# First gate products wait part by part, weight rests stand earlier, and the last sum signals by halves

## The chip, the cores and the metric

The kernel runs on all 8 cores of one Trainium2 chip. Two cores share one of the 4 batch elements: each computes the first two blocks for all 1024 tokens of its element and the last two for its own 512. The time is device microseconds of the slowest core.

## The reference, cut to what matters

```python
x = x + attn_a(layernorm(x))      # attention without softmax, folded into one 128x128 matrix
x = x + ffn(layernorm(x))         # f1: 1024 tokens
x = x + attn_b(layernorm(x))      # softmax attention, 16 heads
x = x + ffn(layernorm(x))         # f2: the core's own 512 tokens

def ffn(x):                       # x: tokens x 128
    scores = x @ Wg.T             # 8 experts
    topk_scores, topk_idx = top_k(scores, 2)
    gate = silu(einsum('td,ehd->teh', x, W1))      # h = 352
    up = einsum('td,ehd->teh', x, W2)
    y = einsum('teh,edh->ted', gate * up, W3)
    w = einsum('tke,tk->te', one_hot(topk_idx), topk_scores)
    return einsum('te,ted->td', w, y)              # only the two chosen experts count
```

## The kernel before

Four stages run one after another with a barrier between them: `attention_a`, `feed_forward` (f1, T = 8 tiles of 128 tokens), `softmax_attention`, `feed_forward` (f2, T = 4). The change lies in `feed_forward` alone, so it acts twice.

`feed_forward` sorts the (token, expert) items by expert into pieces of up to 128 rows, one expert each: S = 2T + 7, that is 23 pieces in f1 and 15 in f2. TensorE (PE) turns the normed tokens and computes the scores; VectorE (DVE) picks the best two and computes each item's place; two one-hot products on PE then make two tables: the row that stands at each place (`p_table`, L826, copied to `x_index` at L739) and, later, the weights and tokens (`p_weight`, L830, copied at L750 to L752). Between them DVE works out which expert owns each piece and writes it to `piece` (L748). GpSimd (POOL) gathers the rows of each piece from HBM by an indirect DMA (L605), six pieces ahead, the later ones each after a `silu_done`; the gathers rotate over seven semaphores `gathered`.

The piece loop runs over `STEPS`, -2 to FULL + 9, and every engine writes its own part of a step j in a fixed order:

- PE: the gate and up products of piece j (L848), six matmuls of 352 columns: high x by high w, high x by low w, low x by high w, each for gate and up; the load of the next expert's number (`load_expert`, L836); the turn of hidden piece j - 1 (L860, three transposes); the turn of the rows of piece j + 2 (L864); the down products of piece j - 2 (L875); from step 10 on the sum products of output tile j - 10 (L885, four matmuls: high and low part of y, each for two halves of the tokens). At the end PE turns the sum back (L892).
- ScalarE (ACT): silu into `hid` (L638), the copy of both turns into `turned` (L643), the high part of x (L646, `x_high`), the high part of y (L652, `high_done`).
- DVE: `hid` times up (L770), the low part of x (L775, `x_low`), the weighted accumulation into `both` (L781), the low part of y (L787, `low_done`), the one-hot `spread` (L763).

High and low parts are how a fp32 product is made of fp32r products: `x_parts` holds an x and its rest. For the weights, `w_high` is made in the stage before; the rests (`split_weights`, L675, in place over `w_in`) are made by DVE in f1, expert by expert in three batches (`W_PARTS = (0, 3, 4, E)`), and counted by `w_low`. f2 finds them made.

Before the loop PE runs a few warming matmuls (`keep_warm`, L146). After it both halves of the sum are copied out of PSUM (`p_sum`), one by ACT (L654) and one by DVE (L790), both after `summed` has counted all FULL = 2T tiles; PE turns them back, and DVE adds them to x (L793) and, in f1, starts the statistics of the next norm. In f2 SyncE (SP) stores each half after its add.

The two places where PE waits in this code:

```python
                    if first and j == 0:
                        pe.wait_ge(w_low, E)
                    pe.wait_ge(x_low, j + 1)
...
                    pe.wait_ge(spread_done, added + 1)
                    pe.wait_ge(low_done, added + 1)
```

Of the kernel before, what the change touches and what calls it, by code (L numbers as in the profile page):

```python
# [16 lines left out]
P = 128  # L17
# [427 lines left out]
def feed_forward(nc, c, padded, tag, T, norm, next_norm=None, out=None):  # L445
# [27 lines left out]
    SUMS = 2  # L473
    STEPS = range(-XT_LEAD, FULL + SUM_LAG)
    with ExitStack() as ctx:
# [191 lines left out]
        def _(dve):  # L667
# [80 lines left out]
            nc.vector.tensor_copy(piece[:], whose[:]).then_inc(piece_ready, 1)  # L748
            dve.wait_ge(weight_table_ready, 1)
# [4 lines left out]
            if first:  # L754
                split_weights(2)
# [33 lines left out]
            dve.wait_ge(summed, FULL)  # L789
# [12 lines left out]
        def _(pe):  # L802
# [34 lines left out]

            experts = {}
            for j in STEPS:
                if 0 <= j < S:  # L840
                    if first and j == 0:
                        pe.wait_ge(w_low, E)
                    pe.wait_ge(x_low, j + 1)
                    if j >= 2:
                        pe.wait_ge(mult_done, j - 1)
                    for m, (x_part, w_part) in enumerate(((0, 0), (0, 1), (1, 0))):
                        for n, bank_of in enumerate((p_gate, p_up)):
                            last = nc.tensor.matmul(bank_of[j % 2][:, 0:HID], x_parts[j % 3][:, x_part, :],  # L848
                                                    w_parts[w_part][:, bass.ds(experts[j], 1), n, :].rearrange("p a h -> p (a h)"),
                                                    start=m == 0, stop=m == 2)  # L850
                    last.then_inc(both_ready, 1)
                    if j + 1 < S:
                        load_expert(j + 1)
                hidden, x = turns(j)
                if (hidden or x) and j > STEPS[0]:
                    pe.wait_ge(turn_copied, turned_at(j - 1))
# [4 lines left out]
                if x:  # L861
                    nxt = j + XT_LEAD
                    pe.wait_ge(gathered[nxt % len(gathered)], 16 * (nxt // len(gathered) + 1))
                    last = nc.tensor.transpose(p_turn[:, HID_PAD:HID_PAD + P], x_slot[:, nxt, :], c.ident)  # L864
                if hidden or x:
                    last.then_inc(turn_ready, 1)
                if j == -1:
                    load_expert(0)
# [11 lines left out]
                if 0 <= added < FULL:  # L880
                    pe.wait_ge(spread_done, added + 1)
                    pe.wait_ge(low_done, added + 1)
                    for n in range(2):
                        for m in range(SUMS):
# [3 lines left out]
                    last.then_inc(summed, 1)  # L888
# [660 lines left out]
```

## Time and profile before

| what | us |
|---|---|
| median of 3 runs, lowest and highest | 323.69, 323.32 to 338.02 |
| the profiled execution's own time | 324.58 |
| its span on the slowest core (7), and on the fastest (4) | 322.8, 318.6 |
| PE busy in the span | 289.0 (90%) |
| DVE busy | 210.2 (65%) |
| ACT busy | 184.1 (57%) |
| POOL busy | 56.1 (17%) |
| first feed-forward stage on core 7, from its first memset to its last add of x | 28.55 to 123.9 |
| second feed-forward stage on core 7, to the end | 259.3 to 322.8 |

The span runs from the first to the last instruction of a core; the execution's own time is what the device reports and includes what lies around the span. Busy times are of one execution. In the rows below, the number in square brackets at a line's end is the idle time of that engine before it and what ended it. The granted clock is in shares of full speed: 1.00 is the 2.4 GHz level of PE and 0.50 the 1.2 GHz level. PEld is PE's weight load, which overlaps its matmuls.

### The profile page before, as it was taken

The page shows a single profiled execution, that of the slowest core. Times are in us where ns is not written, and L with a number is a line of the kernel's source. Part 1 is how long each engine was busy: PE and PEld are TensorE (multiplying, and loading weights), DVE is VectorE, ACT ScalarE, POOL GpSimd, SP SyncE. Part 2 cuts the span into 40 slices and gives each one's busy share as a digit, 9 for nine tenths or more (in the row PEclk, how much of TensorE's full clock was granted, in tenths as well). Part 3 has the DMA queues.
Part 4 walks back from the last instruction along what each step waited for, and adds up shares of the span by engine and source line. Part 5 has one row for each costly group of instructions (what it writes and reads, how often), then busy time and mean ns, then how long its engine had stood idle before and what let it go on. Part 6 is the DMA issues. An engine that isn't in the chain of part 4 may idle for free. (4 is left out here: it accounts for less than half of the span.)

```text
span 322.8 us, 5868 instructions; the slowest of 8 cores (318.6 to 322.8 us)
## 1 busy us (share of the span) xinstructions
PE 289.0 (90%) x1900; PEld 216.6 (67%) x1900; DVE 210.2 (65%) x579; ACT 184.1 (57%) x370; POOL 56.1 (17%) x73
## 2 busy tenths in 40 slices
PE   8788897799999983987999999999999887789994
PEld 3465395699999962544666667676766443789993
DVE  3658965357666646698978788888850455235763
ACT  2147973556555434597575867666678340256651
POOL 0400036344220001045010103000000004624000
PEclk9979555999999996999999999999999957679998
DMA  7992002111000000003000200300000000753000
GB/s 163 313 331 87 2 14 43 35 27 33 24 18 3 0 0 2 0 1 67 2 0 2 65 2 2 66 2 0 3 0 3 2 33 24 35 32 29 7 2 33
DMA packets 4126, 12.16 MB, mean 38 GB/s; under 512 B 1057, under 2 KB 1698, under 8 KB 3842
## 3 DMA queue, kind: packets, MB, share of 16 engines
q1 hardware_dynamic: 2882, 9.30, 10.0%
q0 software_dynamic: 1216, 2.49, 6.7%
q8 instruction: 17, 0.28, 0.4%
q14 instruction: 11, 0.09, 0.1%
HBM read 9.16 MB, written 1.05 MB: 32 GB/s over the span
## 5 line engine op out<-in xcount | busy, mean ns | idle before, releaser
L1202 DVE TENSOR_REDUCE s_row_max<-s_bank 128x1 f32<-128x512 f32 x128 | 80.6, 684 | 13.9 <-PE s_bank L1331 13.8
L1141 ACT ACTIVATE s_prob<-s_bank 128x512 f32<-128x512 f32 x128 | 69.0, 608 | 30.4 <-PE s_bank L1359 29.8
L1359 PE MATMUL s_bank<-s_q_st,k_pad 128*128 128x256 f32 x256 | 55.2, 304 | 0.8 <-ACT s_whole L1128 0.6
L1359 PEld LDWEIGHTS s_bank<-s_q_st,k_pad 128*128 128x128 f32 x256 | 42.9, 189 | 18.1 <-ACT s_prob L1141 9.3
L1331 PE MATMUL s_bank<-k_pad,s_q_st 128*128 128x512 f32 x128 | 52.4, 422 | 2.0 <-DVE s_row_max L1202 1.5
L605 POOL DMA_INDIRECT f_x_slot<-x_rows,f_x_index x38 | 36.8, 969 | 80.6 <-DVE f_x_index L739 41.6
L848 PE MATMUL f_bank<-w_high,f_x_parts 128*128 x152 | 41.5, 358 | 1.8 <-DVE f_x_parts L775 1.4
L643 ACT ACTIVATE f_turned<-f_bank 128x512 f32<-128x512 f32 (+2 forms) x44 | 23.7, 538 | 20.1 <-PE f_bank L864 13.4
L1372 PE MATMUL s_bank<-s_prob,v_all 128*32 128x256 f32 x512 | 34.3, 385 | 0.4 <-ACT s_prob L1141 0.4
L638 ACT ACTIVATE hid<-f_bank 128x352 f32<-128x352 f32 x38 | 17.6, 462 | 28.4 <-PE f_bank L848 27.0
L875 PE MATMUL f_bank<-w_out,f_turned 128*128 x228 | 32.7, 281 | 0.4 <-DVE both L781 0.3
L770 DVE TENSOR_TENSOR hid<-hid,f_bank 128x352 f32<-128x352 f32 x38 | 19.8, 522 | 18.9 <-ACT hid L638 12.0
L848 PEld LDWEIGHTS f_bank<-w_high,f_x_parts 128*128 128x128 f32 x152 | 28.0, 206 | 3.6 <-issue 2.4
L875 PEld LDWEIGHTS f_bank<-w_out,f_turned 128*128 128x128 f32 x228 | 29.1, 195 | 1.4 <-issue 1.4
L1331 PEld LDWEIGHTS s_bank<-k_pad,s_q_st 128*128 128x128 f32 x128 | 23.8, 188 | 7.2 <-DVE s_row_max L1202 4.6
L885 PE MATMUL f_bank<-f_spread,f_y_parts 128*128 128x512 f32 (+1 forms) x96 | 24.5, 377 | 1.4 <-DVE f_y_parts L787 1.4
L775 DVE TENSOR_TENSOR f_x_parts<-f_turned,f_x_parts 128x128 fp32r<-128x128 f32 x38 | 11.0, 292 | 21.0 <-ACT f_x_parts L646 21.0
L860 PE MATMUL f_bank<-pack_first,hid 128*128 128x128 f32 x114 | 19.5, 282 | 4.6 <-ACT f_turned L643 4.6
L1372 PEld LDWEIGHTS s_bank<-s_prob,v_all 128*32 128x32 f32 x512 | 13.3, 109 | 13.5 <-issue 4.5
L848 PE MATMUL f_bank<-w_in,f_x_parts 128*128 x76 | 19.7, 342 | 0.0
L860 PEld LDWEIGHTS f_bank<-pack_first,hid 128*128 128x128 f32 x114 | 14.7, 145 | 6.3 <-ACT f_turned L643 5.2
L652 ACT ACTIVATE f_y_parts<-both 128x128 fp32r<-128x128 f32 x24 | 7.5, 311 | 17.5 <-DVE both L781 10.6
(165 smaller groups left out, 391.6 us busy)
## 6 DMA issues: line engine op xcount, KB each, us to landing
w_in<-in_w_in SPq DMA_DIRECT2D x2, 1408.0 KB, 13.6
w_out<-in_w_out SPq DMA_DIRECT2D x2, 768.0 KB
k_pad<-s_k_st SPq DMA_DIRECT2D x12, 128.0 KB, 2.4
pack_b<-in_pack_b SPq DMA_DIRECT2D x1, 777.0 KB
f_x_slot<-x_rows,f_x_index POOLq DMA_INDIRECT x38
x<-in_x SPq DMA_DIRECT2D x2, 256.0 KB, 4.5
x_rows<-both SPq DMA_DIRECT2D x2, 256.0 KB, 3.2
pack_first<-in_pack_first SPq DMA_DIRECT2D x1, 320.0 KB, 4.3
```

What stands on the lines that cost most here:

```text
L605: nc.gpsimd.indirect_dma_start(x_slot[:, j, :], None, x_rows, bass.IndirectOffsetOnAxis(ap=x_index[:, j:j + 1].bitcast(U32), axis=0)).then ...
L643: nc.scalar.activation(turned[j % 3][:, at], p_turn[:, at], ACT.Copy).then_inc(turn_copied, 1)
L770: nc.vector.tensor_tensor(h, h, p_up[j % 2][:, 0:HID], ALU.mult).then_inc(mult_done, 1)
L848: last = nc.tensor.matmul(bank_of[j % 2][:, 0:HID], x_parts[j % 3][:, x_part, :], w_parts[w_part][:, bass.ds(experts[j], 1), n, :].rearran ...
L860: last = nc.tensor.transpose(p_turn[:, n * P:(n + 1) * P], hid[(j - HID_LAG) % HID_RING][:, n * P:(n + 1) * P], c.ident)
L875: last = nc.tensor.matmul(p_y, turned[(done + HID_LAG) % 3][:, n * P:(n + 1) * P], c.w_out[:, bass.ds(experts[done], 1), n, :].rearrange(" ...
L885: last = nc.tensor.matmul(p_sum[m], y_parts[added % SUM_RING][:, n, :], spread[added % SUM_RING][:, m * SUM_COLS:(m + 1) * SUM_COLS], star ...
L1141: nc.scalar.activation(prob[n % (2 * GH)][:].rearrange("p a q -> p (a q)"), e_bank(n)[:], ACT.Exp, scale=SCALE).then_inc(exp_done, 1)
L1202: nc.vector.reduce_max(row_max[u % 2][:, t, h, half:half + 1], p_s[n % RING][:], AX_X).then_inc(max_done, 1)
L1331: nc.tensor.matmul(p_s[n % RING][:], q_st[g][:, at + t * P:at + (t + 1) * P], k_pad[g % 2][h][:, half * HALF:(half + 1) * HALF], start=Tru ...
L1359: last = nc.tensor.matmul(e_bank(n)[:, a * UQ:(a + 1) * UQ], k_pad[g % 2][h][:, first:first + P], q_st[g][:, at:at + UQ], start=True, stop ...
L1372: last = nc.tensor.matmul(p_o[STRIP * h:STRIP * (h + 1), 0:UQ], v_all[:, blk, g * GH + h, :], prob[pair % 2 * GH + h][:, a, :], start=blk ...
```

## The change

1. **First gate, part by part.** The product of piece j waits for the high part of x (`x_high`) at its start and for the low part (`x_low`) only before the last two of its six matmuls. At j = 0 the wait for all weight rests moves behind the first two matmuls, and there, between the first and the second pair, PE turns the rows of piece 1 (`turn_x(1)`), which before stood in step -1. `load_expert(0)` moves from step -1 to ahead of the loop.
2. **Weight rests earlier.** In f1 the third batch of `split_weights` (experts 4 to 7) moves ahead of DVE's wait for the weight table.
3. **The sums.** A sum's first two matmuls wait for the high part of y alone and the other two for the low part. The last sum increments `summed` after each of its last two matmuls: ACT's copy of half 0 starts at FULL and DVE's copy of half 1 at FULL + 1.

Core of the diff:

```diff
             nc.vector.tensor_copy(piece[:], whose[:]).then_inc(piece_ready, 1)
+            if first:
+                split_weights(2)
             dve.wait_ge(weight_table_ready, 1)
...
             dve.wait_ge(weight_at_ready, 1)
-            if first:
-                split_weights(2)
...
-            dve.wait_ge(summed, FULL)
+            dve.wait_ge(summed, FULL + 1)
             nc.vector.tensor_copy(y_sum[1][:], sum_half(1)).then_inc(sum_copied[1], 1)
...
+            def turn_x(nxt):
+                pe.wait_ge(gathered[nxt % len(gathered)], 16 * (nxt // len(gathered) + 1))
+                return nc.tensor.transpose(p_turn[:, HID_PAD:HID_PAD + P], x_slot[:, nxt, :], c.ident)
+
             experts = {}
+            load_expert(0)
             for j in STEPS:
                 if 0 <= j < S:
-                    if first and j == 0:
-                        pe.wait_ge(w_low, E)
-                    pe.wait_ge(x_low, j + 1)
+                    pe.wait_ge(x_high, j + 1)
                     if j >= 2:
                         pe.wait_ge(mult_done, j - 1)
                     for m, (x_part, w_part) in enumerate(((0, 0), (0, 1), (1, 0))):
+                        if j == 0 and m == 1:
+                            pe.wait_ge(turn_copied, 1)
+                            turn_x(1).then_inc(turn_ready, 1)
+                            if first:
+                                pe.wait_ge(w_low, E)
+                        if m == 2:
+                            pe.wait_ge(x_low, j + 1)
...
                 hidden, x = turns(j)
+                if j == -1:
+                    continue
...
                 if x:
-                    nxt = j + XT_LEAD
-                    pe.wait_ge(gathered[nxt % len(gathered)], 16 * (nxt // len(gathered) + 1))
-                    last = nc.tensor.transpose(p_turn[:, HID_PAD:HID_PAD + P], x_slot[:, nxt, :], c.ident)
+                    last = turn_x(j + XT_LEAD)
...
-                if j == -1:
-                    load_expert(0)
...
                     pe.wait_ge(spread_done, added + 1)
-                    pe.wait_ge(low_done, added + 1)
+                    pe.wait_ge(high_done, added + 1)
                     for n in range(2):
+                        if n:
+                            pe.wait_ge(low_done, added + 1)
                         for m in range(SUMS):
...
-                    last.then_inc(summed, 1)
+                            if n and (m == SUMS - 1 or added == FULL - 1):
+                                last.then_inc(summed, 1)
```

PE at the start of f1's piece loop, before (L864 is the turn of rows, L836 the load of an expert's number, L848 gate and up products):

```order
L146 MATMUL f_bank<-pack_first 128x512
L864 MATMUL f_bank<-pack_first,f_x_slot 128x128 [waits f1_gathered0,f1_piece_ready]
L864 MATMUL f_bank<-pack_first,f_x_slot 128x128 [waits f1_gathered1,f1_turn_copied]
L836 TENSOR_LOAD f_piece
L836 ISA x2
L848 ISA [waits f1_x_low,f1_w_low]
L848 MATMUL f_bank<-w_high,f_x_parts 128x352
L848 ISA
L848 MATMUL f_bank<-w_high,f_x_parts 128x352
L848 REGISTER_ALU
L848 MATMUL f_bank<-w_in,f_x_parts 128x352
```

The same place of PE in the changed kernel (its L840 is the turn of rows, its L858 the gate and up products):

```order
L836 TENSOR_LOAD f_piece [waits f1_piece_ready]
L836 ISA x2
L840 MATMUL f_bank<-pack_first,f_x_slot 128x128 [waits f1_gathered0]
L858 ISA [waits f1_x_high]
L858 MATMUL f_bank<-w_high,f_x_parts 128x352
L858 ISA
L858 MATMUL f_bank<-w_high,f_x_parts 128x352
L840 MATMUL f_bank<-pack_first,f_x_slot 128x128 [waits f1_gathered1,f1_turn_copied]
L858 REGISTER_ALU [waits f1_w_low]
L858 MATMUL f_bank<-w_in,f_x_parts 128x352
```

The second turn moved behind the first pair, the expert's load ahead of the first turn, and the waits for the low part and the rests behind the pair.

DVE between the piece table and the loop of f1, difference (L675 are the rests; L752 to L754 of the changed kernel are the copies of the weight table, L750 to L752 before):

```order
 L748 CAST f_piece<-f_whose 1x46
-L750 COPY f_token_at<-f_bank 128x16
-L751 COPY f_weight_at<-f_bank 128x24
-L752 TENSOR_TENSOR f_weight_at<-f_weight_at,f_bank 128x24
 L675 TENSOR_TENSOR w_in<-w_in,w_high 128x704 x4
+L752 COPY f_token_at<-f_bank 128x16
+L753 COPY f_weight_at<-f_bank 128x24
+L754 TENSOR_TENSOR f_weight_at<-f_weight_at,f_bank 128x24
```

The four rests stand ahead of the three copies.

PE at the last sum of f2, before (L885 the sum products, L892 the turn back):

```order
L885 MATMUL f_bank<-f_spread,f_y_parts 128x256 [waits f2_low_done,f2_spread_done]
L885 MATMUL f_bank<-f_spread,f_y_parts 128x256 x3
L892 MATMUL f_bank<-pack_first,f_x_slot 128x128 [waits f2_sum_copied0]
L892 MATMUL f_bank<-pack_first,f_x_slot 128x128
L892 MATMUL f_bank<-pack_first,f_x_slot 128x128 [waits f2_sum_copied1]
```

And in the changed kernel (L895 the sum products, L903 the turn back):

```order
L895 MATMUL f_bank<-f_spread,f_y_parts 128x256 [waits f2_high_done,f2_spread_done]
L895 MATMUL f_bank<-f_spread,f_y_parts 128x256
L895 MATMUL f_bank<-f_spread,f_y_parts 128x256 [waits f2_low_done]
L895 MATMUL f_bank<-f_spread,f_y_parts 128x256
L903 MATMUL f_bank<-pack_first,f_x_slot 128x128 [waits f2_sum_copied0]
```

The wait for the low part moved behind the first pair.

## Rows read from the trace of the kernel before

**Rows 1.** Span and mean granted clock of the last core.

```profile
core 7: 322.8 us, clock 0.913
```

**Rows 2.** Timeline, core 7, f1's first gate; start us, us, engine, line, operation.

```profile
47.66 0.17 DVE L750 COPY f_token_at<-f_bank 128x16 f32<-128x16 f32 x1 [2.03 <-issue]
...
48.17 3.33 DVE L675 TENSOR_TENSOR w_in<-w_in,w_high 128x704 fp32r<-128x704 f32 x4
51.43 0.48 DVE L775 TENSOR_TENSOR f_x_parts<-f_turned,f_x_parts 128x128 fp32r<-128x128 f32 x2
...
50.05 0.31 ACT L646 ACTIVATE f_x_parts<-f_turned 128x128 fp32r<-128x128 f32 x1
...
51.99 0.95 PE L848 MATMUL f_bank<-w_high,f_x_parts 128*128 x2 [1.44 <-DVE f_x_parts L775]
52.73 0.79 PE L848 MATMUL f_bank<-w_in,f_x_parts 128*128 x2
53.32 0.79 PE L848 MATMUL f_bank<-w_high,f_x_parts 128*128 x2
53.91 0.41 PE L864 MATMUL f_bank<-pack_first,f_x_slot 128*128 128x128 f32 x1
53.98 0.94 PE L848 MATMUL f_bank<-w_high,f_x_parts 128*128 x2
```

**Rows 3.** Chain that ended last, one loop step of f2; start us, us, what.

```profile
289.93 0.11 PE f_bank L864
290.04 0.68 PE f_bank L875 x6
290.72 0.96 PE f_bank L848 x6
```

**Rows 4.** Timeline, core 7, f2's first gate.

```profile
272.49 0.45 PE L864 MATMUL f_bank<-pack_first,f_x_slot 128*128 128x128 f32 x1 [0.56 <-DMA f_x_slot<-x_rows,f_x_index]
...
273.29 0.31 ACT L646 ACTIVATE f_x_parts<-f_turned 128x128 fp32r<-128x128 f32 x1
...
274.32 0.45 PE L864 MATMUL f_bank<-pack_first,f_x_slot 128*128 128x128 f32 x1 [1.38 <-DMA f_x_slot<-x_rows,f_x_index]
...
275.12 0.95 PE L848 MATMUL f_bank<-w_high,f_x_parts 128*128 x2 [0.36 <-issue]
...
276.46 0.79 PE L848 MATMUL f_bank<-w_high,f_x_parts 128*128 x2
```

**Rows 5.** The fourth gather of f2 on core 1: instruction, landing, turn.

```profile
L605 POOL DMA_INDIRECT f_x_slot<-x_rows,f_x_index x1: 944/944/944, 274.6 to 274.6; - x1
...
DMA to landing us min/median/max: 6.9/6.9/6.9
...
281.58 0.34 PE L864 MATMUL f_bank<-pack_first,f_x_slot 128*128 128x128 f32 x1
```

**Rows 6.** Timeline, core 7, end of f1.

```profile
118.07 0.29 DVE L787 TENSOR_TENSOR f_y_parts<-both,f_y_parts 128x128 fp32r<-128x128 f32 x1 [0.38 <-ACT f_y_parts L652]
...
118.51 1.17 PE L885 MATMUL f_bank<-f_spread,f_y_parts 128*128 128x512 f32 x4 [0.45 <-DVE f_y_parts L787]
...
119.71 0.60 ACT L654 ACTIVATE f_x_slot<-f_bank 128x512 f32<-128x512 f32 x1 [1.67 <-PE f_bank L885]
...
121.06 0.69 DVE L793 TENSOR_TENSOR x<-x,f_bank 128x512 f32<-128x512 f32 x1 [0.65 <-PE f_bank L892]
```

**Rows 7.** Timeline, core 7, end of f2.

```profile
318.07 0.71 PE L885 MATMUL f_bank<-f_spread,f_y_parts 128*128 128x256 f32 x4 [0.90 <-DVE f_y_parts L787]
318.82 0.38 ACT L654 ACTIVATE f_x_slot<-f_bank 128x256 f32<-128x256 f32 x1 [1.22 <-PE f_bank L885]
```

**Rows 8.** Timeline, core 7, POOL: f1's fifth gather.

```profile
50.20 1.33 POOL L605 DMA_INDIRECT f_x_slot<-x_rows,f_x_index  x1 [0.27 <-issue]
```

**Rows 9.** Windows, core 7: us, busy of each engine, PEclk, DMA share, GB/s.

```profile
275.00:280.00 5.00, 4.88 (x18) 4.74 (x19) 1.09 (x3) 1.33 (x5) 3.59 (x4) 0.50 0.92 43
```

**Rows 10.** Timeline, core 7, ACT, in f2's second step.

```profile
283.04 0.60 ACT L643 ACTIVATE f_turned<-f_bank 128x512 f32<-128x512 f32 x1 [2.50 <-remote]
```

## The prediction

> **What bounds the kernel now.** I read four views, in this order. The spans of the cores come first, because the time is that of the slowest core: that is core 7, at 322.8 us, 4.2 behind the fastest [rows 1]. Then the timeline of the first feed-forward stage at its first gate product, engine by engine [rows 2]. Then the chain of waits, which in the second feed-forward stage is an unbroken run of PE work, and the same place of that stage in the timeline [rows 3, 4]. Last the landing of the gathers [rows 5] and the two stage ends [rows 6, 7].
>
> The reader should see in them that once a piece loop runs, PE is never idle: a step is three hid turns, one x turn, six down products and six gate products back to back. A PE gain before the loop is therefore kept to the end of the stage, unless a gather is late. The change touches three such places, twice each.
>
> In the first stage the first gate pair starts at 51.99, 0.08 after the low x parts end (51.43 + 0.48 = 51.91) [rows 2]. These low parts were ready to be made at 50.36, where ACT's high part ends (50.05 + 0.31), but DVE was inside the four weight rests, 48.17 to 51.50. Ahead of the weight table's copies DVE sat idle for 2.03 us.
>
> **First gate, first stage (f1, 23 pieces).** After the change DVE does the four rests straight after the piece table, where its idle time began: 47.66 - 2.03 = 45.63, plus 3.33, ends at 48.96. The copies of the weight table (0.5 us, L750 to L752, from 47.66 to the rests at 48.17) end at 49.5. The first low part is then made at 50.4 and DVE is no bound by 0.9 us. PE now waits for the high part alone: start 50.36 + 0.08 = 50.44 instead of 51.99, 1.55 us sooner.
>
> Against that stands the turn of the second rows, now inside the group. A gate group takes 53.32 + 0.79 - 51.99 = 2.12 us at this clock. The turn's cost there I take from the next step, where a turn (53.91) stands between two groups: the next pair starts 0.07 after it (53.98). I suppose that this pair takes a first pair's time again, 52.73 - 51.99 = 0.74, against the 0.59 of the pair at 53.32. That makes 0.07 + 0.15, about 0.21 us. Gain 1.55 - 0.21 = **1.3 us**. The second group needs the second high part: its turn now stands at 50.44 + 0.74 = 51.2, copy and high part are through 1.1 later, 52.3 (as 272.49 to 273.60 in [rows 4]), while the first group ends at 52.8; so it is not late, and neither is its low part 0.3 later. The load of the first expert number moves ahead of the first turn, where PE still runs two warming products; it costs nothing there.
>
> **First gate, second stage (f2, 15 pieces).** No rests here. The high part ends at 273.29 + 0.31 = 273.60, the pair can start 0.08 later, at 273.68, and the turn follow at 274.42 (0.74 later); its rows landed just before 274.32, as the DMA wait ahead of that turn shows [rows 4]. Then the last four products: 0.07 + 0.73 + 0.79, end at 276.01, where before the group ended at 276.46 + 0.79 = 277.25. Gain 1.24. It is the same if the second gather is late, since then the pair (0.74) and the 0.36 of issue between turn and gate (the expert load, now earlier) are still out of the way: about 1.1 to 1.2.
>
> What is late next is a gather. On core 1 the fourth gather was issued at 274.6, landed 6.9 later, 281.5, and its turn, the fourth, ran at 281.58 [rows 5]: that core has no slack at all and would give the whole 1.2 back. The bounds are 0 and 1.24; the two slowest cores are not core 1, but their gathers come from the same memory, so I take the middle, **0.6 us**.
>
> The Trainium skill, "DMA: Bandwidth & Descriptors" (Anatomy of one DMA, SWDGE path), fits such a DMA as 2.0 us plus its bytes over 436 thousand per us, by which a gather of 64 KB would land in 2.15 us and never bind here. By that page's fit alone the term would be 1.24 and the time 0.6 lower. The 6.9 us of core 1 is against it, and I go by the row.
>
> **Last sum.** In the first stage DVE's low part runs 118.07 to 118.36 and the four sum products 118.51 to 119.68; both copies start at 119.71 [rows 6]. Now the two high products run while DVE still makes the low part (high part ready where DVE starts, 118.04), and after it only two are left. The first of them ends one product after 118.51; the six gate products of 352 columns take 0.96 in the loop, 0.16 each, so starts of 512 columns lie about 0.23 apart, and one of the four (1.17) takes 1.17 - 3 x 0.23 = 0.48. It ends at 118.99 and signals ACT, which copies from 119.02 instead of 119.71. DVE's copy starts 0.23 later and is through (0.69, as the add of that size) before the turned-back sum arrives. The add at 121.06, which heads the norm of the next stage, moves by **0.7 us**. In the second stage the products have half the columns: 0.71 for four, starts 0.12 apart, so one takes 0.36 and ACT starts 0.03 behind it, at 318.46 instead of 318.82 [rows 7]. Add and store of the output move with it: **0.35 us**.
>
> **Waits in the loops.** Each gate group now waits twice (high, then low parts), each sum too: 23 + 15 gates and 16 + 8 sums, 62 waits more. Queued behind them is all of PE's work, and ACT and DVE wait for that. They are met long before in the loop. A turn whose wait for its gather is met takes 0.11 in the chain, no more than one of the six down products behind it (0.68) [rows 3]: so I price a met wait at 0, bounds 0 and 0.1 (about one such turn).
>
> **The rests beside the gathers.** They now run beside the first three gathers instead of later ones. A gather on POOL takes 0.94 us [rows 5], the one that lay at the end of the rests 1.33 [rows 8]. I take 0, since the second turn now stands behind the first pair and the third behind the first group, a cover of 0.74 us and of 2.1; the worst is three times 0.39, 1.2 us.
>
> The Trainium skill's page "SBUF — State Buffer" (SBUF: two separate sides) has an exclusive port pair of DVE and GpSimd: certain DVE operations lock the descriptor writing of such DMAs out until they end. For two-input operations like these rests its section "Who interferes with whom" has only GpSimd's reads blocked. By the first rule each gather would wait for a rest of 0.83, by the second none; the row's 0.39 lies between.
>
> **Sum.** 1.3 + 0.7 + 0.6 + 0.35 = 2.95 us. The profiled execution took 324.58 us, 1.8 of them around its span. It becomes 321.6. It lay 0.9 above the median of the three runs (323.69), and the median is what is compared: 323.69 - 2.95 = **320.7 us**.
>
> **Rivals.**
> - *The gathers take the second stage's gain.* For it: core 1 above. Against: the cores that set the time show no such turn. 323.69 - 2.35: 321.3 us.
> - *No gather is late on the slow cores.* Then the second stage gives its whole 1.24 and the sum is 3.59: 320.1 us. For it: on core 7 both turns of [rows 4] follow their DMA at once, and later rows of the chain are PE work alone. Against it: core 1. (This is the case of the Trainium skill's fit above.)
> - *The clock rises earlier.* PE's granted clock is 0.50 (the 1.2 GHz level) from 275 to 280, though PE is busy for 4.88 us of it [rows 9]; before, it had waited for gathers. The first gate of f1 runs at the same pace. With the pair moved into that waiting it may rise one gate group sooner: such a group takes 2.12 there and 0.96 in the loop, so 1.16 in each stage, 2.3 at best. I take 1.5: 319.2 us. Against it: in the second stage a hole before the turn remains.
> - *The rests slow the gathers.* The price of 1.2 above falls on the first stage's 1.3: 321.9 us.
> - *Met waits cost PE.* This is the one that ends slower. A wait in the middle of a group keeps PE from having the next weights loaded: 62 times 0.1 is 6.2, less 2.95: 326.9 us. It decides from 2.95 / 62 = 0.048 us per wait. Against it stands the turn of 0.11 that carries one.
> - *The last core is another one.* Core 7 lost 2.5 us to a wait of ACT that only it shows [rows 10]. Should such a stall fall on the last core more heavily than in the runs before, the gain vanishes in it: 323.7 us.
>
> **How the numbers follow.** Forecast 0.47, gathers take it 0.15, no gather late 0.12, clock 0.08, rests 0.07, waits 0.04, another core 0.07. The range reaches down to the clock's case and up past the rests' case by the 0.9 that the profiled execution lay over the median: 319.0 to 322.8; it leaves out the waits and the other core. A measurement of this kernel tells about 2% from no change, 6.5 us; no likely case reaches 317.2 or 330.2. Faster by over 2%: 0.02; within: 0.96; slower: 0.02 (waits at over 0.15 each).
>
> **What would show it.** Right: in the first stage a gate pair near 50.4 with a turn between it and the other four, first silu about 1.3 sooner after the first turn; the four rests before the weight table's copies; sum products in twos, the first add of x 0.7 sooner after the last low part; the loop's 0.11, 0.68 and 0.96 us unchanged. Wrong: a step longer than before (waits), turns in the second stage that follow a DMA wait (gathers), gathers of over 1.3 us on POOL (rests), a granted clock that rises at another distance from the first gate.

## The result and the profile after

The changed kernel took 328.16 us (median of 4 runs, 326.46 to 336.92), the kernel before 323.86 us beside it (median of 4). The ratio is 1.0121, 95% interval 1.0068 to 1.0173. On another chip (run c1 below) it was 1.0050, 1.0013 to 1.0087. So the change is slower, by 0.5 to 1.2%. The forecast was 320.7, with a range to 322.8. It is wrong in sign.

The spans of the cores show where to look, those of the changed kernel first, the two dies of the kernel before under them:

```profile
core 0: 317.2 us, clock 0.925
core 1: 314.4 us, clock 0.929
core 2: 321.1 us, clock 0.917
core 3: 314.4 us, clock 0.919
core 4: 322.1 us, clock 0.913
core 5: 322.6 us, clock 0.917
core 6: 320.8 us, clock 0.930
core 7: 324.7 us, clock 0.909
die 0 (median of its cores): 315.8 us, clock 0.922
die 1 (median of its cores): 322.3 us, clock 0.915
```

```profile
die 0 (median of its cores): 319.7 us, clock 0.913
die 1 (median of its cores): 321.0 us, clock 0.917
```

A chip has two dies, of cores 0 to 3 and 4 to 7. In these two executions die 0 gained 3.9 us, more than was forecast, and die 1 lost 1.3. The slowest core is what counts, and it is on die 1.

The timeline of core 7 in the first stage (f1), answering to [rows 2] and [rows 8]:

```profile
46.13 0.18 DVE L739 CAST f_x_index<-f_bank 128x24 int32<-128x24 f32 x1
...
47.60 3.28 DVE L675 TENSOR_TENSOR w_in<-w_in,w_high 128x704 fp32r<-128x704 f32 x4
48.60 3.11 POOL L605 DMA_INDIRECT f_x_slot<-x_rows,f_x_index  x1 [0.27 <-issue]
...
52.54 0.95 PE L858 MATMUL f_bank<-w_high,f_x_parts 128*128 x2 [0.79 <-ACT f_x_parts L646]
...
53.93 0.45 PE L840 MATMUL f_bank<-pack_first,f_x_slot 128*128 128x128 f32 x1 [0.44 <-DMA f_x_slot<-x_rows,f_x_index]
...
55.59 0.46 ACT L638 ACTIVATE hid<-f_bank 128x352 f32<-128x352 f32 x1 [0.57 <-issue]
...
57.55 0.27 PE L840 MATMUL f_bank<-pack_first,f_x_slot 128*128 128x128 f32 x1
...
58.31 0.49 PE L858 MATMUL f_bank<-w_high,f_x_parts 128*128 x2
...
59.92 0.60 ACT L643 ACTIVATE f_turned<-f_bank 128x512 f32<-128x512 f32 x1 [2.03 <-remote]
60.57 0.55 PE L872 MATMUL f_bank<-pack_first,hid 128*128 128x128 f32 x3 [1.77 <-issue]
```

Two things stand in it that the forecast did not have.

First, the second gather takes 3.11 us on POOL, beside the four rests. In [rows 5] such a gather took 0.94. Its rows land late, the turn inside the first group waits for them (53.93), and the first silu starts 55.59 - 46.13 = 9.46 us after the index copy. In the kernel before it started 54.15 - 44.09 = 10.06 after it:

```profile
44.09 0.18 DVE L739 CAST f_x_index<-f_bank 128x24 int32<-128x24 f32 x1
...
54.15 0.46 ACT L638 ACTIVATE hid<-f_bank 128x352 f32<-128x352 f32 x1 [2.95 <-PE f_bank L848]
```

The gain is 0.6, not 1.3. All eight cores of the changed kernel have the held gather (3.07 to 3.11).

Second, the x turn of 57.55 ended at 57.82, and its copy on ACT, which had been waiting 2.03 us, starts only at 59.92, 2.1 later. PE ran on to the end of its gate group (58.80) and stood for 1.77. In the second stage (f2) the chain that ended last holds the same:

```profile
282.70 2.46 another core or an unknown queue
285.17 0.02 issue
285.19 0.61 ACT f_turned L643
```

I call this a late signal: the work is in the records as done, and its semaphore is posted 0.4 to 5.2 us later (all runs). In the semaphore records of the trace, PE's signals of that time are then posted one after the other, some 0.075 us apart. Among PE, ACT, DVE and POOL only PE's are late, and only around the first gate groups of a stage. Summed over a core (signals that are late together are added), the four cores of die 1 have about 13, 8, 13 and 11 us of it; in the kernel before 4, 1, 2 and 10; die 0 has none in either. These sums are rough: on that die some 15 of PE's signals a core stand in no record, so which work a late record belongs to is partly inferred. It is the wait of [rows 10], which the forecast took for an accident.

What the late signals cost is seen without them, in the time from the first to the sixth silu (five loop steps), mean of four cores. On die 0 it is 9.6 us in f1 and 9.8 in f2 before, 10.3 and 11.0 changed; on die 1 it is 10.7 and 11.5 before, 13.4 and 13.1 changed. So the dies of the changed kernel, 5.7 us apart in the mean of their spans, are 5.2 apart in these ten steps alone.

Part of that is the clock. Where PE stood idle for a late signal, its granted clock could fall back to the 1.2 GHz level for a while behind it, as on core 4 of the changed kernel (in the rows: us, busy of each engine, PEclk, DMA share, GB/s; a gate group takes 2.12 us at 0.50 and 0.96 in the loop):

```profile
280.00:283.00 3.00, 0.86 (x6) 0.57 (x4) 0.00 (x0) 0.20 (x1) 0.94 (x1) 1.00 1.15 42
283.50:286.00 2.50, 2.50 (x12) 2.50 (x13) 1.11 (x3) 1.50 (x4) 0.94 (x1) 0.50 0.31 21
287.00:290.00 3.00, 3.00 (x26) 2.96 (x25) 1.24 (x4) 2.00 (x5) 0.94 (x1) 1.00 1.01 25
```

Core 7 has the same in f2, core 6 in f1 and core 4 in both stages. The two cores of die 1 whose clock fell in f2 took 14.8 and 14.7 us for its five steps, the two others, whose late signals are also shorter, 11.4 and 11.6.

f2's first gate, answering to [rows 4]:

```profile
277.46 0.45 PE L840 MATMUL f_bank<-pack_first,f_x_slot 128*128 128x128 f32 x1 [0.71 <-DMA f_x_slot<-x_rows,f_x_index]
...
279.12 0.46 ACT L638 ACTIVATE hid<-f_bank 128x352 f32<-128x352 f32 x1 [0.56 <-PE f_bank L858]
```

From the second turn to the first silu it is 1.66 us. Before it was 277.29 - 274.32 = 2.97, by the next row and [rows 4]. But on this core the second turn itself came 6.5 us after the index copy, where it had come 5.5 after it, as its rows landed later. From the index copy to the first silu the core gained only 0.3 (8.4 to 8.1).

```profile
277.29 0.46 ACT L638 ACTIVATE hid<-f_bank 128x352 f32<-128x352 f32 x1 [1.87 <-PE f_bank L848]
```

The end of f1, answering to [rows 6], from the last low part to the first add of x: 2.43 us, where it was 121.06 - 118.07 = 2.99.

```profile
120.79 0.29 DVE L787 TENSOR_TENSOR f_y_parts<-both,f_y_parts 128x128 fp32r<-128x128 f32 x1 [0.38 <-ACT f_y_parts L652]
...
123.22 0.69 DVE L793 TENSOR_TENSOR x<-x,f_bank 128x512 f32<-128x512 f32 x1 [0.41 <-PE f_bank L903]
```

A number for a die below is the mean over its four cores of each core's median span over all runs, where a core that ran at a granted clock under 0.885 is left out of its run; where too few undisturbed runs were left there is no ratio.

### The profile page after: what moved, and what is told of

It reads as the page before. It is cut to its first block and busy times, and to the rows that moved or that the text cites. A ratio compares the mean times of both kernels' runs of the same rounds, so it can differ in the third digit from the quotient of the medians.

```text
span 324.7 us, 5865 instructions; the slowest of 8 cores (314.4 to 324.7 us)
## 1 busy us (share of the span) xinstructions
PE 290.6 (90%) x1900; PEld 217.1 (67%) x1900; DVE 210.5 (65%) x579; ACT 184.0 (57%) x370; POOL 57.6 (18%) x73
## 3 DMA queue, kind: packets, MB, share of 16 engines
HBM read 9.16 MB, written 1.05 MB: 31 GB/s over the span
## 5 line engine op out<-in xcount | busy, mean ns | idle before, releaser
L605 POOL DMA_INDIRECT f_x_slot<-x_rows,f_x_index x38 | 38.5, 1014 | 80.5 <-DVE f_x_index L739 42.6
L858 PE MATMUL f_bank<-w_high,f_x_parts 128*128 x152 | 41.5, 358 | 1.6 <-ACT f_x_parts L646 1.6
L858 PEld LDWEIGHTS f_bank<-w_high,f_x_parts 128*128 128x128 f32 x152 | 28.1, 207 | 4.1 <-issue 2.9
L775 DVE TENSOR_TENSOR f_x_parts<-f_turned,f_x_parts 128x128 fp32r<-128x128 f32 x38 | 11.1, 293 | 25.2 <-ACT f_x_parts L646 24.5
L895 PE MATMUL f_bank<-f_spread,f_y_parts 128*128 128x512 f32 (+1 forms) x96 | 24.5, 377 | 0.7 <-ACT f_y_parts L652 0.6
L1383 PEld LDWEIGHTS s_bank<-s_prob,v_all 128*32 128x32 f32 x512 | 13.4, 109 | 13.6 <-issue 4.5
L858 PE MATMUL f_bank<-w_in,f_x_parts 128*128 x76 | 20.2, 349 | 0.0
L652 ACT ACTIVATE f_y_parts<-both 128x128 fp32r<-128x128 f32 x24 | 7.5, 311 | 17.7 <-DVE both L781 11.4
```

What stands on the lines that cost most here:

```text
L605: nc.gpsimd.indirect_dma_start(x_slot[:, j, :], None, x_rows, bass.IndirectOffsetOnAxis(ap=x_index[:, j:j + 1].bitcast(U32), axis=0)).then ...
L895: last = nc.tensor.matmul(p_sum[m], y_parts[added % SUM_RING][:, n, :], spread[added % SUM_RING][:, m * SUM_COLS:(m + 1) * SUM_COLS], star ...
L1383: last = nc.tensor.matmul(p_o[STRIP * h:STRIP * (h + 1), 0:UQ], v_all[:, blk, g * GH + h, :], prob[pair % 2 * GH + h][:, a, :], start=blk ...
```

## The experiments

"Late die" in the table is the one that has late signals on that chip (die 1 for the two kernels above and for c1 to c4, die 0 for the others), "other" the other one. Ratios are to the kernel before on the same chip; the column before them has its two dies in the same order. Redrawing the runs at random gives such a die's number a standard error of 0.2 to 0.8 us (the larger where few runs were left), so that a difference of under about 1 us between two rows is not settled.

| run | what | late die | other die | same chip, before | ratio (95%) |
|---|---|---|---|---|---|
| e1 | gate and sum, rests late | 321.0 | 316.3 | 320.4 / 319.1 | 0.9998 (0.9949 to 1.0047) |
| e2 | rests alone | 322.8 | 319.6 | 320.4 / 319.1 | 1.0103 (1.0026 to 1.0181) |
| e3 | sum alone | 319.6 | 317.4 | 320.4 / 319.1 | none; 321.8 and 323.2 us |
| e4 | rests and sum | 322.1 | 317.8 | 320.4 / 319.1 | 1.0046 (1.0009 to 1.0084) |
| g1 | changed, 4 gathers ahead | 315.6 | 315.8 | 320.8 / 318.9 | none; 320.5 us |
| g2 | changed, 80 loads on SyncE | 325.9 | 317.1 | 320.8 / 318.9 | none |
| g3 | changed, 10 transfers on SyncE | 322.8 | 317.4 | 320.8 / 318.9 | none |
| g4 | changed, first group starts late | 323.7 | 316.6 | 320.8 / 318.9 | 1.0029 (0.9913 to 1.0145) |
| c1 | changed, again | 323.1 | 317.2 | 321.0 / 319.9 | 1.0050 (1.0013 to 1.0087) |
| c2 | g1 with the 80 loads | 317.9 | 316.8 | 321.0 / 319.9 | 0.9928 (0.9901 to 0.9956) |
| c3 | e1 with 4 ahead | 315.6 | 315.3 | 321.0 / 319.9 | 0.9892 (0.9847 to 0.9936) |
| c4 | before with 4 ahead | 319.3 | 319.1 | 321.0 / 319.9 | 0.9971 (0.9939 to 1.0002) |
| k1 | before with the 80 loads | 323.1 | 319.9 | 321.1 / 319.8 | 1.0048 (1.0016 to 1.0081) |
| k2 | e1 with 3 ahead | 317.6 | 319.1 | 321.1 / 319.8 | none; 322.9 and 322.9 us |
| k3 | e1 with 5 ahead | 316.4 | 315.8 | 321.1 / 319.8 | 0.9866 (0.9811 to 0.9922) |
| k4 | g1 again | 316.9 | 316.6 | 321.1 / 319.8 | 0.9905 (0.9859 to 0.9951) |
| m1 | changed, rests two and two, 5 ahead | 317.3 | 316.5 | 321.0 / 320.0 | 0.9873 (0.9823 to 0.9923) |
| n1 | as m1, 4 ahead | 315.6 | 315.8 | 321.1 / 319.2 | 0.9854 (0.9808 to 0.9900) |

**The parts one by one.** e1 moves split_weights(2) of the changed kernel back behind the weight table's copies; e2 moves only it in the kernel before; e3 has only this:

```diff
-                    pe.wait_ge(low_done, added + 1)
+                    pe.wait_ge(high_done, added + 1)
                     for n in range(2):
+                        if n:
+                            pe.wait_ge(low_done, added + 1)
...
-                    last.then_inc(summed, 1)
+                            if n and (m == SUMS - 1 or added == FULL - 1):
+                                last.then_inc(summed, 1)
```

e4 is the changed kernel with its loop over gates as before.

> The changed kernel with the four rests back behind the weight table's copies; the other two parts stay. Theory A (rests hold the second gather back on POOL for 3.1 us instead of 0.94): the second gather takes about 0.9 to 1.6 again, the second turn comes some 2 us earlier, and the time falls 1 to 1.5 us below the changed kernel's 328.2, to about 327. Theory B (PE's signals on cores 4 to 7 are held up for 2 to 5 us in the first steps after the first gate, because the gates of the first steps now follow each other with less idle time): the first gate is again bound by the low parts, but the split gate group stays; the stalls stay too, and the time stays at 327 to 328. Rival C (the prediction's own view, the rests cost nothing): first gate 1.3 later, so 329.5. By the prediction's terms this kernel has 0.35 + 0.7 + 0.6 of gain, 322.

> The kernel before with only the four rests moved ahead of the weight table's wait. Theory A (rests hold the second gather back): the first gate starts some 0.9 us earlier at most (low part no longer late, but the second turn, which then comes ahead of the first gate, waits for the second gather); that turn lands 2 us late, so the first gate is no earlier or is later: 324 to 326. Theory B (signals): the order on PE is that of before, so few stalls: 323 to 324.5. Prediction's view: 1.5 us sooner, 322.2.

> The kernel before with only the last sum changed (high products ahead of the low part's wait, signals by halves). By the prediction's terms 0.7 + 0.35 = 1.05 us less than before: 322.8. If waits in the middle of a group cost PE 0.1 each: 24 waits, 2.4 more, 325.2. Theory B says nothing against it: the two ends lie far from the first steps, stalls as before.

> The changed kernel with the first gate's waits and turn undone, so rests and sums alone. Theory A: like the rests alone less the 1.05 us of the sums, 323 to 325. Theory B (what made the change slower sits in the gate's part): near or below before, 322.5 to 324.5, and signals of PE on cores 4 to 7 late by 10 us less in all than in the changed kernel. If neither holds and the sums cost: 326 or more.

On the other die each part can be read by itself. The sum gives 1.7 (e3), against a forecast of 1.05. The gate gives 1.1 more (e1 below e3). The rests cost 0.5 (e2), which is within the error. On the late die the gate costs 1.4 (e1 above e3), and the rests 2.4 (e2) or 2.5 (e4 above e3). Theory A was right that the early rests hold the second gather. B was wrong to expect few late signals in e2 and e4: their profiled runs have 1.5 to 8.3 us summed on each core of that die. Of the rests' 2.4 in e2, 1.0 to 1.2 is a first silu that comes later, and that is on both dies of its profiled run (11.3 and 11.1 us after the index copy, 10.1 before). The gather of e2, core 4:

```profile
44.30 3.28 DVE L675 TENSOR_TENSOR w_in<-w_in,w_high 128x704 fp32r<-128x704 f32 x4
45.33 3.07 POOL L605 DMA_INDIRECT f_x_slot<-x_rows,f_x_index  x1 [0.30 <-issue]
48.70 0.95 POOL L605 DMA_INDIRECT f_x_slot<-x_rows,f_x_index  x1 [0.30 <-issue]
```

and with late rests (e1, core 4):

```profile
43.44 0.18 DVE L739 CAST f_x_index<-f_bank 128x24 int32<-128x24 f32 x1
...
45.94 0.94 POOL L605 DMA_INDIRECT f_x_slot<-x_rows,f_x_index  x1 [0.31 <-issue]
47.19 0.94 POOL L605 DMA_INDIRECT f_x_slot<-x_rows,f_x_index  x1 [0.30 <-issue]
...
52.51 0.47 ACT L638 ACTIVATE hid<-f_bank 128x352 f32<-128x352 f32 x1 [0.84 <-PE f_bank L858]
```

The first silu is 9.07 us after the index copy there (10.0 before): the gate's order alone is worth 0.9.

**What makes signals late.** g1 has AHEAD = 4 for 6. g2 adds to SyncE, behind its stores of the table (g3 in its place ten dma_start of 128 rows of 512 B to an unused tile):

```diff
+            sp.wait_ge(piece_ready, 1)
+            for j in range(10):
+                if j > 2:
+                    sp.wait_ge(silu_done, j - 2)
+                for n in range(8):
+                    sp.value_load(piece[0:1, 1, n:n + 1], min_val=0, max_val=FULL - 1)
```

g4 waits for the first low part and the rests at the head of the first group.

> The changed kernel with 4 gathers ahead instead of 6, so that after index and table are ready 5 gathers follow each other at once instead of 7, and the rest come one in a step. Theory D (the gathers' burst, at 1.25 us each, holds up PE's signals on one die): the late signals of the first steps get less by half or more, the medians of the two dies come within 2 us of each other (5.9 in the changed kernel), and the time falls 2 to 4 us. Theory R (the recording of instructions holds PE's signals up; a gather leaves few such records): no change between the dies. Cost on the undisturbed die: 0 if a gather lands within 4 us, up to 3 if 5 to 7.

> The changed kernel with 80 loads of a number from SBUF on SyncE (24 at once after the piece table, then 8 in each of 7 steps), which move next to no data and change no order elsewhere. Theory R (what one die can record of its instructions and signals is full in the first steps, and PE's signals queue behind it): more late signals on the disturbed die, 3 us or more longer there, nothing on the other die. Theory D (gathers): no change on either die, within 1 us.

> The changed kernel with ten more transfers on SyncE's queue in each feed-forward stage, each of 128 rows of 512 B from the same memory as the gathers, one after the other from the index on. Theory D: more late signals on the disturbed die, 3 us or more longer there, and gathers that land later on both. Theory R: the transfers bring few instructions, so at most 1 us more between the dies.

> The changed kernel whose first gate group waits for the low part (and the weight rests) at its start again; the turn of the second rows stays inside it. Theory B (the dense start is what makes signals late): the first gate starts some 1 us later, and the late signals go back to those of the kernel before, time 325 to 326. If signals are late just as before the edit, the density of the start is not the cause and it is 1 us slower still: 329.

With 4 ahead the late die came down to 315.6, level with the other: 0 to 2.7 us of late signals a core instead of 8 to 13 in the changed kernel. g4's late start did not bring it down (323.7, against 323.1 for the changed kernel in c1): theory B fell. g3's ten transfers changed nothing that shows (322.8), so more bytes and landings alone are not it. g2's loads, which move no data to speak of, put the late die at 325.9 (10 to 17 us summed on each core) and left the other at 317.1.

> The changed kernel as it is, so that it stands beside the others on one chip. Both theories: one die undisturbed with medians of its cores near 316.5 to 317, the other near 323; time about 326 to 328, some 1% above before.

> The changed kernel with 4 gathers ahead and with the 80 loads of a number on SyncE. Theory R (late signals come from more instructions, signals and landings in a short time than one die can pass on, whoever makes them): late signals come back on the disturbed die, which gets 2 us or more longer than with 4 gathers ahead alone (315.6). Theory D (only the gathers' transfers do it): stays within 1 us of 315.6.

> First gate and last sum changed, rests in their old place, 4 gathers ahead. If the rests cost 1 us or more in the first stage by holding the second gather up, the medians of all cores lie 0.3 to 1 us below the changed kernel with 4 ahead (315.7); if the rests' early place is worth its gain once the stalls are gone, 0.5 above it. Time 319.5 to 321, 1% below before.

> The kernel before with only 4 gathers ahead. Late signals of before are few (1 to 3 us on the disturbed die); they go, and the die comes down 1.5 us: time 322 to 323, medians near 318.7 on both dies. If 4 ahead itself is what gains (gathers that land sooner in the second stage), both dies fall by 2 us or more, to 317, and then the change's own parts are worth less than e1 showed.

c3 against c4, both all but free of late signals, is what gate and sum are worth: 3.8 us on the mean core. c4 shows that 4 ahead alone is not the gain (0.3%). In c2 the loads gave back 1.0 to 2.3 us on the late die (against k4 and g1), 0.2 to 1.0 on the other, which looks like theory R. k1 has the loads as the one edit to the kernel before, with k2 to k4 beside it:

> The kernel before with the 80 loads of a number on SyncE, nothing else. Theory R (instructions and signals of whatever engine fill what one die can pass on): late signals of PE appear on the disturbed die where before had few, its median core gets 2 us or more longer, about 323, the other die stays within 0.5 us. Theory D (only gathers): both dies as before, 319 to 321.

> First gate and last sum changed, rests in their old place, 3 gathers ahead. No late signals. A gather is then issued about 1.5 steps (3 us) before its turn, and lands after 2.5 to 4 us: turns in the first stage wait up to 1 us each for a while; I expect the median core at 316 to 318, above the 315.5 with 4 ahead. If it is 315.5 or less, gathers land sooner when fewer are under way.

> As before it, with 5 gathers ahead. Between: with 6 ahead the disturbed die lay 4.7 us above the other (321.0 and 316.3), with 4 ahead 0.3. If late signals come from the length of the burst alone, about half: the disturbed die at 317.5 to 319, the other at 316.

> The changed kernel, all three parts, with 4 gathers ahead, once more, for a chip with the others. Against the same without the rests' move (k2, k3, and 315.5 before): if the early rests hold the second gather up by 2 us and the second turn waits for it, median core 0.2 to 0.7 us above; if their place gains what was predicted (0.3 or more of low parts that are ready sooner), below.

k1: the late die 2.0 us longer, the other 0.1; a row for each in its profiled run:

```profile
die 0 (median of its cores): 325.2 us, clock 0.913
die 1 (median of its cores): 319.7 us, clock 0.912
```

By the time alone this looks as if the loads made PE's signals late. The trace says otherwise. SyncE also stores the output, behind its loads. On core 0, of the late die, the add of the last sum and the store:

```profile
320.82 0.75 DVE L799 TENSOR_TENSOR x<-x,f_bank 128x256 f32<-128x256 f32 x2 [0.49 <-PE f_bank L898]
323.33 0.82 SPq L605 DMA_DIRECT2D out<-x  x2
```

and on core 4, of the other:

```profile
314.66 0.75 DVE L799 TENSOR_TENSOR x<-x,f_bank 128x256 f32<-128x256 f32 x2 [0.49 <-PE f_bank L898]
315.11 0.82 SPq L605 DMA_DIRECT2D out<-x  x2
```

The last load of core 0 started at 322.8, after the adds, and the store went out 2.5 us behind the first of them instead of 0.45. From the last silu to the end the late die takes 12.8 us (mean of its cores) instead of 10.5, the other 10.5 as before. That is 2.3, all of k1's 2.0. In c2 it is 12.1 on the late die and 10.7 on the other, where the same kernel without loads (k4) has 10.1 and 10.2, so there too it is about what the loads gave back; in g2 it is 1.2 of the 2.8 that lie between it and c1, on two chips. Hence none of the three shows by its time that the loads delay PE.

What they do show is that SyncE is held up as well. In the same 15 us, around f2's first gate groups, it got through 12 loads on core 0 and 27 on core 4 (TENSOR_LOAD with its count; then ns min/median/max, first and last start):

```profile
L601 SPq TENSOR_LOAD <-f_piece x12: 3/269/841, 269.7 to 283.7; - x12
L601 SPq TENSOR_LOAD <-f_piece x27: 262/266/283, 268.9 to 283.7; - x27
```

A load starts 0.55 us behind the last one as a rule. On the late die alone up to 4.3 us lie between two of them, among the first 24, which wait for nothing in between. So what is slow there is not PE's own; it touches another engine of the same core in the same stretch.

From the first to the sixth silu, f1 and f2, mean of four cores of each profiled run:

| run | late die | other die | late die longer by, in both |
|---|---|---|---|
| before | 10.7, 11.5 | 9.6, 9.8 | 2.8 |
| changed | 13.4, 13.1 | 10.3, 11.0 | 5.2 |
| e1 (gate and sum) | 11.4, 13.3 | 10.1, 10.9 | 3.7 |
| e3 (sum) | 10.5, 11.5 | 9.7, 10.0 | 2.3 |
| k1 (before, 80 loads) | 10.4, 13.0 | 9.4, 10.0 | 4.0 |
| g2 (changed, 80 loads) | 13.5, 14.5 | 10.1, 10.7 | 7.2 |
| c3 (e1, 4 ahead) | 10.3, 10.5 | 9.9, 10.1 | 0.8 |
| c4 (before, 4 ahead) | 9.8, 9.9 | 9.7, 10.0 | 0.0 |

k1 and g2 have 1.2 and 2.0 more than the kernels that they were made from. Each is a single execution of a core whose neighbours differ by up to 6 us, so this leans towards theory R and does not settle it.

k3 shows that one gather less in the burst takes most of it away (the dies 0.6 apart, where e1's were 4.7). k2 has none left, but is 2.3 us slower on the mean core than k3: its gathers come late (the steps of f2 from the sixth silu on take 20.5 to 23.2 us, 20.5 to 21.0 in the others). k4 lies 0.7 above k3, within what was expected of early rests (0.2 to 0.7), but it has one gather less ahead as well, so it can't be put down to them alone.

**The rests' place.** m1 does two rests early and two behind the weight table's copies (W_PARTS = (0, 3, 4, 6, E), split_weights(2) early, split_weights(3) late), with AHEAD = 5; n1 is the same with AHEAD = 4.

> All three parts, 5 gathers ahead, but only two of the four rests ahead of the weight table's wait, the other two behind its copies. If the second gather is held up for as long as rests follow each other, it takes 3.07 less two rests of 0.80, about 1.5 us, and the third is issued 4.3 us after the index copy (3.75 undisturbed, 5.87 with four early rests). The second turn is then not late any more, first silu 9.0 to 9.3 us after the index copy (9.07 with late rests, 9.1 to 9.8 with early ones). Time as the same without the rests' move, ratio 0.985 to 0.992 to before; the early place then gains nothing, as the first gate waits for its own first pair and the second turn.

> All three parts, two of the four rests early, 4 gathers ahead. With 5 ahead the profiled run still had late signals on one die (about 7 us summed on each of three cores); with 4 they should be under 2. First silu 8.8 us after the index copy as there. Median core 0.3 below the 315.5 of the same without the rests' move: 315.2; ratio to before 0.980 to 0.990.

The timeline of m1, core 4:

```profile
45.96 0.18 DVE L739 CAST f_x_index<-f_bank 128x24 int32<-128x24 f32 x1
...
47.43 1.67 DVE L675 TENSOR_TENSOR w_in<-w_in,w_high 128x704 fp32r<-128x704 f32 x2
48.46 1.47 POOL L605 DMA_INDIRECT f_x_slot<-x_rows,f_x_index  x1 [0.30 <-issue]
50.04 1.69 DVE L675 TENSOR_TENSOR w_in<-w_in,w_high 128x704 fp32r<-128x704 f32 x2
...
54.74 0.46 ACT L638 ACTIVATE hid<-f_bank 128x352 f32<-128x352 f32 x1 [0.55 <-PE f_bank L860]
```

The second gather takes 1.47, as expected (1.5). The first silu comes 54.74 - 45.96 = 8.78 us after the index copy, 0.3 sooner than with late rests and 1.2 sooner than before: the forecast's first term, once the gather is not held up. I had expected no gain from the place. In the spans none shows: the mean core is at 315.7 in n1 and 315.5 in c3, which has the same 4 ahead and late rests. m1's profiled run still has 6.6 to 10.4 us of late signals on three cores, n1's 2.2 on one; and n1 has the lowest ratio of all, 0.9854; its interval overlaps those of c3, k3 and m1, so which of them is best is not settled. All are faster than both kernels.

## Why the prediction was wrong

- *The step that failed* is the one that was not a term: the wait of ACT in [rows 10] stood among the rivals, as a stall that might fall on the last core "more heavily than in the runs before", at 0.07, and at 323.7. It was priced as an accident that can eat the gain. It is a cost that grows with the change: c1's dies are 1.1 us apart before and 5.9 with it, and the slowest core goes with the later die. The prediction says that core 7 "lost 2.5 us" to it; the trace of the kernel before has two such waits on core 7, 4.8 us in all, and shorter late signals on its three neighbours.
- *The rests beside the gathers, taken as 0,* is the second step that failed. It bounded a held gather by the 0.39 of [rows 8], three times; one gather alone was held for 3.11 - 0.94 = 2.2, and the cover of 0.74 that was named for the second turn was short. With the rests alone (e2) the first silu came 10.8 to 11.7 after the index copy, where it was 10.0 to 10.2.
- *First gate of f1, 1.3.* Where the gather was not held so long, the first silu came 1.0 to 1.4 sooner (m1 and n1). In the changed kernel it shrank to 0.4 to 0.9 on the cores of its profiled run, and in c1 one core started its first silu at least 1.1 later than before. By the sixth silu nothing of it is left even on the die without late signals (10.1 + 9.6 us from the index copy before, 9.5 + 10.3 changed).
- *First gate of f2, 0.6.* From the index copy to the first silu it gained 1.5 on the mean of eight cores (9.6 to 8.1), though e2, whose f2 is that of before, has 9.0, so that such a mean moves by 0.6 with no edit. The gathers take most of it back in the next steps: to the sixth silu it is 9.8 + 9.8 before and 7.9 + 11.0 changed on the die without late signals, 0.7 sooner. So the middle of the bounds was near, and the rival that has the gathers take the gain was largely right. With 4 ahead (k4) it is 7.6 + 10.3. In f2 the gathers landed 2.7 to 8.5 us after their issue with 6 ahead (changed, core 0), and 2.5 to 5.3 with 4 (g1, core 4).
- *End of f1, 0.7.* Measured 0.56. *End of f2, 0.35.* From the last silu to the end 10.5 before, 10.1 to 10.3 after: 0.2 to 0.4.
- *Waits in the loops, 0.* Right: the 17 steps of f1 from the sixth silu on take 46.8 to 46.9 us in both kernels. The longer steps before the sixth silu are counted with the late signals and the gathers. *The clock* did not rise sooner on core 7: in f1 0.8 us behind the first silu before and 1.5 changed, in f2 2.9 and 3.3.
- *The sum, 2.95.* Against 2.7 in c1 on the die without late signals (319.9 to 317.2). That is partly luck, as the first term is gone by the sixth silu there. In the two profiled runs of the result the stretch from f1's last silu to f2's index copy took 158.0 before and 156.1 after on that die, 1.9 less, of which the change explains 0.56.

What makes the wait grow is shown in part. Fewer gathers in a burst make it smaller (g1, c3, k3, and c4 for the kernel before), more bytes do not make it larger (g3), a later start of the gate does not make it smaller (g4), and the gate's order makes it larger (the dies are 4.7 apart in e1, 2.2 in e3). Whether more instructions of another engine do is not settled (k1, g2).

What passes too slowly is not shown. It is not PE's alone, since SyncE's loads are held up too. On the die with late signals the trace itself is thinner in every run: 2,574 to 2,621 semaphore records a core in the changed kernel, against 2,845 to 2,853 on the other die; some four fifths of the missing ones are of landings (835 to 873 a core, against 1,052 to 1,059). It is as thin in c3, which has hardly a late signal, so that this marks the die and not the delay; still it points at the writing of the records.

The Trainium skill, "NOTIFIC — the notification-queue block" (7.1 Overflow: three behaviours, one of which stalls the engine), says that this block's inner pipeline holds its producers back rather than lose a record inside. By that rule late signals could be a cost of being profiled, and would go without it. That rule alone does not account for the missing records. No run here was made without records, so this stays open.

## What to carry to other kernels

A wait that no engine of the core explains ("remote", "another core or an unknown queue"), once or twice near the same place of a stage, is a load to be priced: look whether it is on one die only, and what else is issued there. When a change fills idle time at a stage's start, ask of each DMA that GpSimd writes which long DVE operation it now lies beside. A gain at the first step is not kept if the next gathers are late: read it again some steps on. A shorter burst of gathers (4 instead of 6 ahead) turned the change from 0.5 to 1.2% slower into 1.0% faster (k4), and with the rests late or split, 4 or 5 ahead, into 1.1 to 1.5% faster; with 3 ahead it lost 2.3 us again. And when a probe is added on an idle engine, look first in its own trace for what stands behind it there: k1's 2.0 us was an output store behind the loads.

## What the runs showed of the hardware

A gather on POOL that starts inside a rest ends 0.82 to 0.83 us after the end of a rest: after the one it started in, where it was the fourth or fifth (1.60 and 1.30 in e1), and after the last of the four, where it was the second beside early rests (3.07). Why it missed the two ends between is open; m1 can't tell, since there the rest that it started in was also the last.

The Trainium skill, "SBUF — State Buffer" (SBUF: two separate sides), has certain DVE operations lock the writing of such descriptors out until they end. That each held gather ends just behind a rest agrees with it, though the rests are two-input operations, of which the prediction notes that another section blocks only GpSimd's reads; whether the gather's own reading of `f_x_index` counts as one, no run here tells. By that rule alone the second gather of core 7 in the changed kernel would have been through after the rest in which it started (48.40 to 49.28), in 1.5 us; it took 3.11.
